# A decoder layer on one core: the weight folds of the prologue moved into self-attention, the first key inputs made ahead, gates moved to GpSimd

## The chip, the cores and the metric

The kernel runs on one core of one Trainium2 chip. The metric is the device time of one execution in microseconds. A profiled execution has a span (first to last instruction) and a time of its own, which is a little more than the span. Engine names: PE is TensorE (PEld its weight loads), DVE is VectorE, ACT is ScalarE, POOL is GpSimd, SP is SyncE, which only issues transfers here.

## The reference

Batch 128, sequence 64, width 128, all float32. Three blocks, each with a residual and a layer norm behind it:

```
x = layernorm(x + self_attention(x))        # 16 heads of 8, causal, spectrally scaled W_qkv, W_proj
x = layernorm(x + cross_attention(ctx, x))  # 16 heads of 64; keys and values from norm(ctx) and norm(x),
                                            # mask; output norm with its own gain
x = layernorm(x + experts(x))               # query -> 8 heads x (128 + 128) keys, best row and best key,
                                            # index clamped into a table of 2048 experts, relu gate
hidden = gelu(x W_in.T + sum_h (x . in_a[i_h]) g_h in_b[i_h])
out    = hidden W_out.T + sum_h (hidden . out_a[i_h]) g_h out_b[i_h]
```

The spectral scale of each of the two self-attention weights is sigma_param / (v W u2), with v and u2 from one step with the given vector u.

## The kernel before

Two batch rows make one pair, so there are 64 pairs, and each tile has 128 partitions. The program is three blocks with a barrier between them.

**Prologue** (in decoder_layer, up to L285). SP makes 15 loads of weights and constants. POOL makes constants, then one power (L191), then zeroes the two row buffers (L193). DVE and PE work out the spectral norms and DVE scales w_self (L225 to L229). PE makes three kinds of folded weights, 16 heads each, out of the tile factors: fold_a (query times key, L278, copied by ACT at L253), fold_b (value times output) and fold_g (expert query times expert keys, copied by DVE at L234). kv_gb, the gains laid out by halves, is copied by DVE at L243.

**Self-attention**, 64 pairs, a software pipeline in which each engine has an order written out in its function step(s). SP loads xqk_t (L367), x_t and x_row for a pair; PE projects queries and keys (L433) and values (L438), makes scores (L399, L404), transposes probabilities (L417), multiplies by values (L453) and projects (L391). DVE takes the row maximum (L576), subtracts it (L592), sums (L615), inverts (L622). ACT does the exponentials (L518), the copies out of PSUM (L474, L490, L501, L512) and POOL scales the probabilities (L555) and applies the norm (L548, into X).

**Cross-attention and experts**, one block, again 64 pairs with an order per engine. Of pair s in step s PE does: inputs_turn (transposes of kv, L822, and of the normed X of pair s-3, L826), queries in four groups (L839), scores (L850, L855), turn (L865), values (L873), output (L882); and for older pairs similarities (L891), expert_hidden (L900), expert_turn (L908), expert_out (L917). DVE takes maxima and sums for the softmax (L1193, L1201), the moments of both norms, the best row and key of each head (L1268, L1302, L1312), the index (L1331), the gates, and all sums over the gathered expert rows (L1371, L1390, L1401, L1434). The gates are four small operations in DVE's queue: gate_sum (L1323), gate_all (L1334), gate (L1342) and gate_out with its sum (L1351). POOL does the small powers for the norms (o_eps, L1122, for instance), half of the softmax scaling (L1143), the affine part of the key input (L1108, L1111) and the eight gathers of expert rows of a pair (L1155). The key input of a pair goes: two loads from ctx and two from X, moments on DVE (L1209, L1218), scales on POOL, norm on ACT (L957), affine on POOL, transposes on PE (L822).

An engine runs its queue in order. PSUM bank 5 holds one group of similarities at a time, so each L891 waits until DVE has read the previous group (L1276, or L1312 for the keys). PSUM bank 4 holds queries, the transposes and the output of cross-attention in turn, so L822 waits until DVE has read the output (L1234).

Of the kernel before, what the change touches and what calls it, by code (L numbers as in the profile page):

```python
# [5 lines left out]
ALU = mybir.AluOpType  # L6
# [7 lines left out]
P = 128  # L14
BATCH, SEQ, DIM = 128, 64, 128
PAIRS = BATCH // 2
EDGE = 10
HEADS = 16
# [39 lines left out]
def decoder_layer(nc, x, xT, ctx_in, mask, w_attn, u_attn, sig_qkv, sig_proj,  # L58
                  gains, wq_t, wk_t, wv_t, wout, ffn_wq, keys_t, w_in_last, w_out_last, table, out):
    with ExitStack() as stack:  # L60
# [32 lines left out]
        rows = [sb(f"rows{p}", [P, FH, TABLE]) for p in range(2)]  # L93

        GX, BX, GL, BL, GO, BO = range(6)

        consts_ready = sem("consts_ready")
        const_step = sem("const_step")
        rows_zeroed = sem("rows_zeroed")
        weights_in = sem("weights_in")  # L100
        self_in = sem("self_in")
        fold_in = [sem(f"fold_in{n}") for n in range(3)]
        norm_a = sem("norm_a")
        norm_row = sem("norm_row")
        norm_copied = sem("norm_copied")
        norm_sq = sem("norm_sq")
        norm_pow = sem("norm_pow")
        norm_c = sem("norm_c")
        norm_cb = sem("norm_cb")
        self_ready = sem("self_ready")  # L110
        fold_done = sem("fold_done")
        fold_a_copied = sem("fold_a_copied")
        fold_copied = sem("fold_copied")
        mask_in = sem("mask_in")
        mask_ready = sem("mask_ready")


        with ExitStack() as prep:
            def prep_sb(name, shape, dt=F32):
                return prep.enter_context(nc.sbuf_tensor(name, shape, dt))  # L120

            factors = prep_sb("factors", [P, 6, 8, DIM])
            rows_i = prep_sb("rows_i", [P, KEYS], mybir.dt.int32)
            mask_u8 = prep_sb("mask_u8", [P, SEQ], U8)
            u_self = prep_sb("u_self", [P, 4 * DIM])
            wu = prep_sb("wu", [P, 4 * DIM])
            a_self = prep_sb("a_self", [P, 2])
            row_self = prep_sb("row_self", [1, 4 * DIM])
            row_sq = prep_sb("row_sq", [1, 4 * DIM])
            norms = prep_sb("norms", [1, 4])  # L130
            norms_p = prep_sb("norms_p", [1, 4])
            powers = prep_sb("powers", [1, 4])
            sigmas = prep_sb("sigmas", [1, 2])
            c_row = prep_sb("c_row", [1, 2])
            c_all = prep_sb("c_all", [P, 2])

            block = prep.enter_context(nc.Block())

            def fold_ps(n):

                return bank[:, 2 + 2 * n:4 + 2 * n, 0:2 * DIM].rearrange("p e (c d) -> p e c d", c=2)

            @block.sync
            def _(sp):
                sp.dma_start(w_self[:, :], w_attn).then_inc(self_in, 16)
                sp.dma_start(u_self[:, :], u_attn.partition_broadcast(P)).then_inc(self_in, 16)
                sp.dma_start(sigmas[:, 0:1], sig_qkv.rearrange("(a n) -> a n", a=1)).then_inc(self_in, 16)
                sp.dma_start(sigmas[:, 1:2], sig_proj.rearrange("(a n) -> a n", a=1)).then_inc(self_in, 16)
                sp.dma_start(mask_u8[:, :], mask).then_inc(mask_in, 16)
                for n, w in enumerate((wq_t, wk_t, wv_t, wout, ffn_wq, keys_t)):  # L150
                    sp.dma_start(factors[:, n, :, :], w.rearrange("(c p) d -> p c d", p=P)).then_inc(fold_in[n // 2], 16)
                sp.dma_start(gb[:, :, :].rearrange("p a b -> p (a b)"), gains.partition_broadcast(P)).then_inc(weights_in, 16)
                sp.dma_start(hid_w[:, :], w_in_last).then_inc(weights_in, 16)
                sp.dma_start(out_w[:, :, :], w_out_last.rearrange("(c p) d -> p c d", p=P)).then_inc(weights_in, 16)
                sp.dma_start(last_row[:, :], table[LAST, :].partition_broadcast(P)).then_inc(weights_in, 16)
                sp.wait_ge(weights_in, 4 * 16)

            @block.gpsimd
            def _(pool):
                made = 0  # L160

                def settle(instruction):

                    nonlocal made
                    made += 1
                    instruction.then_inc(const_step, 1)
                    pool.wait_ge(const_step, made)

                settle(nc.gpsimd.memset(ident[:, :], 0.0))
                settle(nc.gpsimd.affine_select(out=ident[:, :], in_=ident[:, :], compare_op=ALU.not_equal, fill=1.0,  # L170
                                               base=0, pattern=[[-1, P]], channel_multiplier=1))
                settle(nc.gpsimd.iota(rows_i[:, :], pattern=[[-1, KEYS]], base=KEYS, channel_multiplier=0))
                settle(nc.gpsimd.memset(powers[:, 0:2], 0.5))
                settle(nc.gpsimd.memset(powers[:, 2:4], -0.5))
                settle(nc.gpsimd.memset(eps_t[:, :], EPS))
                settle(nc.gpsimd.memset(mhalf[:, :], -0.5))
                settle(nc.gpsimd.memset(mones[:, :], -1.0))
                settle(nc.gpsimd.memset(causal[:, :, :], 0.0))
                for b in range(2):
                    half = causal[SEQ * b:SEQ * b + SEQ, :, :]  # L180
                    settle(nc.gpsimd.affine_select(out=half, in_=half, compare_op=ALU.is_ge, fill=NEG, base=0,
                                                   pattern=[[0, 4], [-1, SEQ]], channel_multiplier=1))
                settle(nc.gpsimd.memset(head_of[:, :], 1.0))
                for j in range(4):
                    quad = head_of[32 * j:32 * j + 32, :]
                    settle(nc.gpsimd.affine_select(out=quad, in_=quad, compare_op=ALU.is_ge, fill=0.0, base=0,
                                                   pattern=[[-HD, 4]], channel_multiplier=1))
                    settle(nc.gpsimd.affine_select(out=quad, in_=quad, compare_op=ALU.is_ge, fill=0.0, base=HD - 1,
                                                   pattern=[[HD, 4]], channel_multiplier=-1))
                pool.wait_ge(norm_sq, 4)  # L190
                nc.gpsimd.tensor_tensor(norms_p[:, :], norms[:, :], powers[:, :], ALU.pow).then_inc(norm_pow, 1)  # L191
                for p in range(2):
                    nc.gpsimd.memset(rows[p][:, :, :].rearrange("p h c -> p (h c)"), 0.0).then_inc(rows_zeroed, 1)  # L193

            @block.vector
            def _(dve):
                nc.vector.memset(ones_row[:, :], 1.0).then_inc(consts_ready, 1)
                nc.vector.memset(onesb_row[:, :], 1.0).then_inc(consts_ready, 1)
                dve.wait_ge(const_step, 2)
                nc.vector.tensor_copy(identb[:, :], ident[:, :]).then_inc(consts_ready, 1)  # L200
                dve.wait_ge(const_step, 3)
                nc.vector.tensor_scalar(rev_row[:, :], rows_i[:, 0:XROWS], float(XROWS - KEYS), None,
                                        ALU.add).then_inc(consts_ready, 1)

                dve.wait_ge(self_in, 4 * 16)
                nc.vector.tensor_tensor(wu[:, :], w_self[:, :], u_self[:, :], ALU.mult).then_inc(norm_a, 1)
                dve.wait_ge(norm_a, 1)
                nc.vector.tensor_reduce(a_self[:, 0:1], wu[:, 0:3 * DIM], AX_X, ALU.add).then_inc(norm_a, 1)
                nc.vector.tensor_reduce(a_self[:, 1:2], wu[:, 3 * DIM:4 * DIM], AX_X, ALU.add).then_inc(norm_a, 1)
                dve.wait_ge(norm_row, 1)  # L210
                nc.vector.tensor_copy(row_self[:, :], bank[0:1, 0, :]).then_inc(norm_copied, 1)
                nc.vector.tensor_copy(norms[:, 0:2], bank[0:1, 1, 0:2]).then_inc(norm_sq, 1)
                dve.wait_ge(norm_copied, 1)
                nc.vector.tensor_tensor(row_sq[:, :], row_self[:, :], row_self[:, :], ALU.mult).then_inc(norm_sq, 1)
                dve.wait_ge(norm_sq, 2)
                nc.vector.tensor_reduce(norms[:, 2:3], row_sq[:, 0:3 * DIM], AX_X, ALU.add).then_inc(norm_sq, 1)
# [77 lines left out]
def self_attention(nc, bank, x, xT, X, w_self, ident, identb, causal, head_of, eps_t, mhalf, mones):  # L294

    with ExitStack() as stack:
# [65 lines left out]
        def _(sp):  # L362
# [18 lines left out]
            steps(step)  # L381

        @block.tensor
        def _(pe):
            def scores(n, r):

                if r.real():
# [1179 lines left out]
```

## Time and profile before

| | us |
|---|---|
| median of 3 runs (lowest, highest) | 1804.81 (1803.85, 1807.0) |
| profiled execution, its own time | 1806.86 |
| its span | 1805.1 |
| PE, DVE, ACT, POOL busy in the span | 1690.8, 1671.6, 1534.7, 1256.3 |
| mean granted TensorE clock | 0.969 of full |

Busy times are unions of the instructions of an engine. Matmuls are pipelined and their ends are modelled, so PE at 100% is not PE at its peak; the distance from the start of one group of matmuls to the start of the next says more. In a timeline row the number in front is the start in us from the span's start, the second the time that the merged instructions took, and the bracket tells how long the engine was idle before and what released it.

### The profile page before, as it was taken

The page shows a single profiled execution, that of the slowest core. Times are in us where ns is not written, and L with a number is a line of the kernel's source. Part 1 is how long each engine was busy: PE and PEld are TensorE (multiplying, and loading weights), DVE is VectorE, ACT ScalarE, POOL GpSimd, SP SyncE. Part 2 cuts the span into 40 slices and gives each one's busy share as a digit, 9 for nine tenths or more (in the row PEclk, how much of TensorE's full clock was granted, in tenths as well). Part 3 has the DMA queues.
Part 4 walks back from the last instruction along what each step waited for, and adds up shares of the span by engine and source line. Part 5 has one row for each costly group of instructions (what it writes and reads, how often), then busy time and mean ns, then how long its engine had stood idle before and what let it go on. Part 6 is the DMA issues. An engine that isn't in the chain of part 4 may idle for free.

```text
span 1805.1 us, 49416 instructions
## 1 busy us (share of the span) xinstructions
PE 1690.8 (94%) x13738; PEld 1302.6 (72%) x13738; DVE 1671.6 (93%) x7268; ACT 1534.7 (85%) x4806; POOL 1256.3 (70%) x2011
## 2 busy tenths in 40 slices
PE   4999999599999999999999999999999999999961
PEld 3677777477777777777777777777777777777730
DVE  4999999337999999999999999999999999999997
ACT  1888888388999999999999999999999999999932
POOL 3677777436777777777777777777777777777662
PEclk8999999799999999999999999999999999999975
DMA  4222222001111111111111111111111111111010
GB/s 117 55 65 62 61 62 63 21 8 28 26 28 31 28 25 26 40 33 32 28 33 33 35 32 32 30 32 33 32 30 32 35 32 29 30 35 27 22 24 17
DMA packets 131555, 65.07 MB, mean 36 GB/s; under 512 B 75392, under 2 KB 122880, under 8 KB 131284
## 3 DMA queue, kind: packets, MB, share of 16 engines
q1 hardware_dynamic: 90324, 34.13, 7.4%
q0 software_dynamic: 40960, 27.78, 6.2%
q8 instruction: 115, 1.88, 0.4%
q14 instruction: 156, 1.28, 0.2%
HBM read 227.03 MB, written 4.19 MB: 128 GB/s over the span
## 4 chain that ended last, share of the span: by engine, by line
PE 57%; DVE 12%; issue 5%; ACT 5%; SPq 1%; DMA 1%; POOL 1%; DVEq 0%; ACTq 0%; POOLq 0%
PE bank L839 11%; PE bank L891 9%; PE bank L873 9%; PE bank L855 9%; PE bank L882 9%; PE bank L865 5%; DVE prod L1401 2%; DVE bank L1390 2%; DVE key_y L1312 1%; PE bank L917 1%; DVE bank L1434 1%; PE bank L850 1%; PE bank L822 1%; PE bank L900 1%; ACT xprobs L1007 1%
## 5 line engine op out<-in xcount | busy, mean ns | idle before, releaser
L1155 POOL DMA_INDIRECT rows<-in_table,index x512 | 525.9, 1027 | 205.2 <-issue 138.9
L1007 ACT ACTIVATE xprobs<-bank,ntop 128x128 f32<-128x128 f32 x1024 | 357.0, 361 | 0.0
L855 PEld LDWEIGHTS bank<-kv_t,xq_t 128*128 128x128 f32 x2048 | 250.5, 193 | 61.6 <-issue 60.6
L839 PEld LDWEIGHTS bank<-kv_t,fold_a 128*128 128x128 f32 x2048 | 251.3, 194 | 41.7 <-ACT kv_t L986 39.7
L891 PE MATMUL bank<-fold_g,ex_t 128*128 128x512 f32 x512 | 269.4, 608 | 10.4 <-DVE row_hit L1276 5.6
L839 PE MATMUL bank<-kv_t,fold_a 128*128 128x128 f32 x2048 | 277.0, 279 | 1.8 <-ACT xq_t L997 1.3
L855 PE MATMUL bank<-kv_t,xq_t 128*128 128x128 f32 x2048 | 272.1, 276 | 0.0
L873 PE MATMUL bank<-xprobs_t,kv 128*128 128x512 f32 x512 | 264.6, 599 | 0.0
L1390 DVE SCALAR_TENSOR_TENSOR bank<-rows,lin_g,bank 128x256 f32<-128x256 f32 x512 | 246.1, 481 | 0.4
L882 PE MATMUL bank<-fold_b,z_t 128*128 128x128 f32 x2048 | 239.3, 275 | 0.7 <-ACT z_t L1033 0.7
L882 PEld LDWEIGHTS bank<-fold_b,z_t 128*128 128x128 f32 x2048 | 233.8, 192 | 1.5 <-ACT z_t L1033 1.5
L1007 ACT ACTIVATION_READ_ACCUMULATOR xprobs<-bank,ntop 128x1 f32 x1024 | 208.3, 203 | 0.0
L1401 DVE CUSTOM_DVE_ANT_0 prod<-act_h,rows 128x256 f32<-128x256 f32 x512 | 191.1, 420 | 2.2 <-ACT act_h L1044 0.2
L1193 DVE TENSOR_REDUCE ntop<-bank 128x4 f32<-128x512 f32 x256 | 173.7, 678 | 18.7 <-PE bank L855 18.6
L997 ACT ACTIVATE xq_t<-bank 128x512 f32<-128x512 f32 x256 | 149.6, 584 | 41.5 <-PE bank L839 41.5
L555 POOL TENSOR_TENSOR probs<-probs,inv 128x1024 f32<-128x1024 f32 x64 | 121.7, 1902 | 83.6 <-DVE inv L622 83.6
L1434 DVE SCALAR_TENSOR_TENSOR bank<-rows,lout_g,bank 128x128 f32<-128x128 f32 x512 | 176.1, 344 | 1.1
L865 PEld LDWEIGHTS bank<-ident,xprobs 128*128 128x128 f32 x1024 | 123.9, 141 | 67.2 <-issue 35.2
L1143 POOL TENSOR_TENSOR xprobs<-xprobs,xinv 128x512 f32<-128x512 f32 x128 | 133.0, 1039 | 54.4 <-DVE xinv L1201 47.7
L1016 ACT ACTIVATE xprobs<-xprobs,xinv 128x128 f32<-128x128 f32 x512 | 161.9, 389 | 0.0
L1033 ACT ACTIVATE z_t<-bank 128x512 f32<-128x512 f32 x256 | 150.6, 588 | 4.8 <-PE bank L873 4.7
L865 PE MATMUL bank<-ident,xprobs 128*128 128x128 f32 x1024 | 153.8, 273 | 0.4 <-ACT xprobs L1016 0.4
(161 smaller groups left out, 3795.0 us busy)
## 6 DMA issues: line engine op xcount, KB each, us to landing
x_t<-in_xT SPq DMA_DIRECT2D x128, 64.0 KB, 2.1
rows<-in_table,index POOLq DMA_INDIRECT x512, 2.8
xqk_t<-in_xT SPq DMA_DIRECT2D x64, 64.0 KB, 2.1
x_row<-in_x SPq DMA_DIRECT2D x64, 64.0 KB, 2.3
kv_in<-in_ctx SPq DMA_DIRECT2D x128, 32.0 KB, 2.1
kv_in<-X SPq DMA_DIRECT2D x128, 32.0 KB, 1.9
result<-result SPq DMA_DIRECT2D x64, 64.0 KB, 1.5
factors<-in_wq_t SPq DMA_DIRECT2D x1, 512.0 KB, 4.5
```

The lines of the kernel that those rows point to most:

```text
L839: last = nc.tensor.matmul(q_ps[:, h * P:(h + 1) * P], fold_a[:, 4 * c + h, :], x_tokens, start=True, stop=True)
L855: last = nc.tensor.matmul(ps[:, i, :], q_t[n.slot][:, b, h:h + 2, :].rearrange("p h q -> p (h q)"), kv_t[n.slot][:, b, :], start=False, st ...
L865: last = nc.tensor.transpose(turned_ps[:, i * P:(i + 1) * P], probs[u % 2][:, i, :], ident[:, :])
L873: nc.tensor.matmul(z_ps, kv[n.slot][:, u % 2, :], probs_t[u % 2][:, :], start=True, stop=True).then_inc(z_done, 1)
L882: last = nc.tensor.matmul(y_ps, z_t[n.slot][:, h, :, :].rearrange("p b q -> p (b q)"), fold_b[:, h, :], start=(h == 0), stop=(h == HEADS - 1))
L891: nc.tensor.matmul(sims_ps, x_t[n.slot][:, :], fold_g[:, 4 * c:4 * c + 4, :].rearrange("p h k -> p (h k)"), start=True, stop=True).then_in ...
L1007: nc.scalar.activation(probs[u % 2][:, i, :], scores_ps[u % 2][:, i * P:(i + 1) * P], ACT.Exp, bias=ntop[u % 2][:, i:i + 1], accum_out=tot ...
L1155: nc.gpsimd.indirect_dma_start(out=rows[n.slot][:, h, :], out_offset=None, in_=table, in_offset=bass.IndirectOffsetOnAxis(ap=index[n.slot] ...
L1193: nc.vector.tensor_reduce(ntop[u % 2][:, :], scores_ps[u % 2].rearrange("p (i k) -> p i k", i=4), AX_X, ALU.max, negate=True).then_inc(top ...
L1390: nc.vector.scalar_tensor_tensor(hid_ps[:, 0:FFN], weights, lin_g[:, h:h + 1], hid_ps[:, 0:FFN], ALU.mult, ALU.add).then_inc(hidden_step, 1)
L1401: nc.vector.tensor_tensor_reduce(prod[:, h, :], act_h[:, :], rows[n.slot][:, h, A_OUT:A_OUT + FFN], 1.0, 0.0, ALU.mult, ALU.add, lout[:, h ...
L1434: nc.vector.scalar_tensor_tensor(e_resid[n.slot][:, :] if h == FH else out_ps[:, 0:DIM], weights, lout_g[:, h:h + 1], out_ps[:, 0:DIM], AL ...
```

## The change

There is no prologue block any more. Everything that it did stands at the head of the self-attention block's queues or inside its steps:

- SP first loads w_self, u_self, the two sigmas and the factors of fold_a (wq_t and wk_t), then the mask, and goes on to its steps. The other loads follow inside steps: gains at step 6, hid_w and out_w at 7, last_row at 8, eight loads that lay out kv_gb (instead of DVE's copies) at 10 to 17, the key input of pairs 0 and 1 at 14 to 21, and the other four factors in 16 parts of 128 KB at 22 to 37.
- PE does the matmuls of the norms, the first half of fold_a, the broadcast of the scales, the second half of fold_a, and starts its steps once both halves are copied and w_self is scaled. fold_b and fold_g come in four groups of eight matmuls in scores() for the steps 60 to 63. Each group uses the same two banks, and is copied by ACT in one operation of 128x1024.
- POOL zeroes v_blocks (before: DVE) and zeroes the row buffers only when w_self has been scaled.
- The moments, scales, norm and affine part of the key input of pairs 0 and 1 are done in self-attention steps 24 to 52, and left out of the second block (KV_AHEAD = 2).
- The gates: POOL does gate_sum, gate_in, gate_all, gate and gate_out as five operations (function gates) at the head of its step, ahead of the gathers; DVE keeps one sum (gate_last). best_x and best_y get two buffers.
- The orders of all four engines in the second block are written anew. The index of a pair is made early in its step on DVE; on PE, similarities 2 and 3, expert_turn and expert_hidden stand elsewhere; gelu and out_norm come a little later on ACT.

```diff
+            folds(0, 0, fold_ps[1])
+            pe.wait_ge(norm_c, 2)
...
+            nc.tensor.matmul(bank[:, 1, 0:2], ones_row[:, :], c_row[:, :], start=True, stop=True).then_inc(norm_cb, 1)
+            folds(0, 1, fold_ps[2])
+            pe.wait_ge(fold_copied, 2)
+            pe.wait_ge(self_ready, 3)
...
+                f = n.t - PAIRS
+                if 0 <= f < 4:
+                    pe.wait_ge(shifted, PAIRS)
+                    pe.wait_ge(fold_copied, 2 + f)
+                    pe.wait_ge(fold_in[1 + f // 2], 8 * 16)
+                    folds(1 + f // 2, f % 2, fold_ps[0])
...
             def step(s):
                 spread(s.at(2))
                 q_copy(s.at(2))
                 copy_heads(s.at(-2))
+                late_fold_copy(s.at(2))
                 exps(s.at(1))
                 v_copy(s)
                 turn_copy(s.at(-1))
+                if s.t in (34, 46):
+                    kv_norm((s.t - 34) // 12)
...
+            def gates(n):
+                pool.wait_ge(tops_y_done, 2 * (n.t + 1))
+                nc.gpsimd.tensor_tensor(gate_sum[:, :], best_x[n.slot][:, :], best_y[n.slot][:, :], ALU.add).then_inc(gate_sum_done, 1)
+                pool.wait_ge(index_done, n.t + 1)
+                nc.gpsimd.tensor_scalar(gate_in[:, :], index[n.slot][:, :], float(LAST) - 0.5, None,
+                                        ALU.is_le).then_inc(gate_in_done, 1)
...
             def step(s):
+                gates(s.at(-4))
+                kv_affine(s)
+                out_scale(s.at(-3), 1)
+                out_scale(s.at(-2), 0)
+                scale(s.at(-1), 2)
+                bias_x(s.at(-2))
+                gather(s.at(-4), (0, 1, 2))
+                gather(s.at(-4), (3, 4, 5))
+                gather(s.at(-4), (6, 7))
+                kv_scales(s.at(1))
                 scale(s, 0)
                 result_scale(s.at(-6))
```

DVE's new step, from its head to the sums over the gathered rows (pair s-3 gets its index, s-4 its hidden sums, s-5 its result):

```
louts(-5, 6 7)  result_aggregate(-6)  lout_last(-5)  invert(0, 0)  tops(0, 1)  key_tops(-3, 3)  resid_start(-5)
lout_gates(-5)  key_places(-3, 3)  resid_sum(-5, 0)  out_aggregate_2(-2)  route_2(-3)  resid_sum(-5, 1)
gate_last(-4)  resid_sum(-5, 2)  lins(-4)  ...  lin_gates(-4)  out_moments(-1)  resid_sum(-5, 4)  out_gain(-1)
```

## Rows read from the trace of the kernel before

**Rows 1.** Stretches: us, busy us of each engine (instructions), granted clock, DMA share, GB/s.
```profile
0.00:20.00 20.00, 7.29 (x42) 4.86 (x42) 6.42 (x17) 2.89 (x4) 14.25 (x27) 1.00 0.88 237
...
340.00:360.00 20.00, 12.94 (x66) 11.52 (x67) 2.42 (x9) 7.45 (x26) 6.17 (x13) 0.61 0.05 12
...
440.00:1690.00 1250.00, 1246.45 (x8282) 974.92 (x8281) 1241.29 (x6132) 1155.11 (x3765) 927.95 (x1446) 1.00 0.12 31
60.00:300.00 240.00, 231.06 (x3799) 171.64 (x3797) 231.11 (x383) 212.73 (x545) 179.93 (x325) 1.00 0.26 62
```

**Rows 2.** Timeline of PE in the second block: four of its 64 inputs_turn.
```profile
416.86 0.38 PE L822 MATMUL bank<-ident,kv 128*128 128x128 f32 x2
...
1603.46 0.41 PE L822 MATMUL bank<-ident,kv 128*128 128x128 f32 x2
...
1624.95 0.41 PE L822 MATMUL bank<-ident,kv 128*128 128x128 f32 x2
...
1646.90 0.41 PE L822 MATMUL bank<-ident,kv 128*128 128x128 f32 x2 [0.36 <-DVE o_row L1234]
```

**Rows 3.** Timeline of the prologue, and the first matmul of self-attention.
```profile
9.15 1.23 PE L278 MATMUL bank<-factors 64*128 64x128 f32 x8 [0.99 <-DMA factors<-in_wk_t]
...
11.50 10.36 POOL L193 MEMSET rows<- 128x6144 f32 x2
...
11.75 0.15 DVE L221 TENSOR_TENSOR c_row<-c_row,sigmas 1x2 f32<-1x2 f32 x1
...
18.30 3.64 DVE L225 TENSOR_SCALAR w_self<-w_self,c_all 128x128 f32<-128x128 f32 x1
...
22.00 0.27 DVE L229 TENSOR_SCALAR w_self<-w_self,c_all 128x128 f32<-128x128 f32 x1
...
34.17 1.23 PE L433 MATMUL bank<-xqk_t,w_self 128*128 128x128 f32 x4 [4.99 <-DMA xqk_t<-in_xT]
```

**Rows 4.** Self-attention: one load and the matmul behind it (timeline), and the DMA view.
```profile
80.88 0.43 SPq L367 DMA_DIRECT2D xqk_t<-in_xT  x1
...
84.37 0.68 PE L433 MATMUL bank<-xqk_t,w_self 128*128 128x128 f32 x4
...
xqk_t<-in_xT SPq DMA_DIRECT2D x64, 64.0 KB, 2.1
```

**Rows 5.** Timeline: the end of self-attention and the start of the second block.
```profile
320.76 1.06 ACT L518 ACTIVATE probs<-probs 128x1024 f32<-128x1024 f32 x1 [0.84 <-DVE probs L592]
...
327.11 0.28 ACT L512 ACTIVATE heads_out_t<-bank 128x128 f32<-128x128 f32 x1 [0.77 <-PE bank L453]
...
328.86 1.02 ACT L474 ACTIVATE probs_t<-bank 128x1024 f32<-128x1024 f32 x1 [1.47 <-PE bank L417]
...
330.65 0.28 ACT L512 ACTIVATE heads_out_t<-bank 128x128 f32<-128x128 f32 x1 [0.77 <-PE bank L453]
...
334.50 0.45 POOL L548 TENSOR_SCALAR X<-resid,rstd,mean_shift 128x128 f32<-128x128 f32 x1
...
339.05 0.49 DVE L1209 BATCH_NORM_STATS2 kv_stats<-kv_in 128x6 f32<-128x128 f32 x2 [6.24 <-DMA kv_in<-X]
...
343.81 0.69 PE L822 MATMUL bank<-ident,kv 128*128 128x128 f32 x2 [12.32 <-POOL kv L1111]
```

**Rows 6.** Groups by form, 1000 to 1400 us: busy us, mean ns, idle before.
```profile
L1122 POOL TENSOR_TENSOR o_eps<-o_mv,eps_t 128x1 f32<-128x1 f32 x36 | 6.8, 188 | 27.1 <-DVE o_mv L1232 27.1
...
L1351 DVE SCALAR_TENSOR_TENSOR gate_out<-index,gate_all 128x8 f32<-128x8 uint32 x18 | 4.2, 235 | 0.0
...
L1323 DVE TENSOR_TENSOR gate_sum<-best_x,best_y 128x8 f32<-128x8 f32 x18 | 2.9, 160 | 0.0
```

**Rows 7.** Waits of POOL, 440 to 1690 us: total, times, longest.
```profile
POOL o_eps L1122 <- DVE o_mv L1232: 90.2, 58, 2.7
```

**Rows 8.** Timeline of the end: the last index, and the first sum over its rows.
```profile
1769.87 0.17 DVE L1331 TENSOR_TENSOR index<-row_base,key_y 128x8 uint32<-128x8 f32 x1
...
1782.71 0.29 DVE L1371 CUSTOM_DVE_ANT_0 prod<-bank,rows 128x128 f32<-128x128 f32 x1 [3.11 <-DMA rows<-in_table,index]
```

More of the change, by code:

```diff
@@ L288, in decoder_layer @@
-        self_attention(nc, bank, x, xT, X, w_self, ident, identb, causal, head_of, eps_t, mhalf, mones)
+        kvi = KvInput(sb, sem)
+        self_attention(nc, bank, x, xT, X, w_self, ident, identb, causal, head_of, eps_t, mhalf, mones,
+                       w_attn, u_attn, sig_qkv, sig_proj, mask, gains, wq_t, wk_t, wv_t, wout, ffn_wq, keys_t,
+                       w_in_last, w_out_last, table, ones_row, rev_row, key_mask, kv_gb, gb, fold_a, fold_b, fold_g, hid_w,
+                       out_w, last_row, rows, ctx_in, kvi)
@@ L296, in self_attention @@
+def self_attention(nc, bank, x, xT, X, w_self, ident, identb, causal, head_of, eps_t, mhalf, mones,
+                   w_attn, u_attn, sig_qkv, sig_proj, mask, gains, wq_t, wk_t, wv_t, wout, ffn_wq, keys_t,
+                   w_in_last, w_out_last, table, ones_row, rev_row, key_mask, kv_gb, gb, fold_a, fold_b, fold_g, hid_w,
+                   out_w, last_row, rows, ctx_in, kvi):
     with ExitStack() as stack:
@@ L512, in copy_heads, with fold_copy, late_fold_copy @@
                 nc.scalar.activation(heads_out_t[:, :], pv_ps, ACT.Copy).then_inc(heads_copied, 1)
+            def fold_copy(count, kind, half, banks):
+                act.wait_ge(fold_done, count + 1)
+                nc.scalar.activation((fold_a, fold_b, fold_g)[kind][:, 8 * half:8 * half + 8, :]
+                                     .rearrange("p (c e) d -> p e c d", e=2), banks, ACT.Copy,
+                                     scale=XH ** -0.5 if kind == 0 else 1.0).then_inc(fold_copied, 1)
+            for half in range(2):
+                fold_copy(half, 0, half, fold_ps[1 + half])
+            def late_fold_copy(n):
+                f = n.t - PAIRS
+                if 0 <= f < 4:
+                    fold_copy(2 + f, 1 + f // 2, f % 2, fold_ps[0])
             def exps(n):
@@ L518, in exps, with kv_norm @@
                 nc.scalar.activation(probs[n.t % 3][:, :, :], probs[n.t % 3][:, :, :], ACT.Exp).then_inc(exp_done, 1)
+            def kv_norm(t):
+                act.wait_ge(kv_shift_done, t + 1)
+                wait(act, kv_gained, t)
+                for b in range(2):
+                    nc.scalar.activation(kv_hat[:, b, :], kv_in[t][:, b, :], ACT.Identity, bias=kv_shift[:, b:b + 1],
+                                         scale=kv_rstd[:, b:b + 1]).then_inc(kv_hat_done, 1)
             def step(s):
@@ L1058, in step @@
             def step(s):
+                q_copy(s.at(1), 0)
+                exps(s, 3)
+                q_copy(s.at(1), 1)
+                turn_copy(s, 2)
+                z_copy(s, 1)
+                scale(s, 3)
+                gelu(s.at(-4))
+                q_copy(s.at(1), 2)
+                act_copy(s.at(-4))
+                exps(s.at(1), 0)
+                turn_copy(s, 3)
+                z_copy(s, 2)
                 q_copy(s.at(1), 3)
```

642 lines of the change are left out of this document (330 added, 312 removed).

## The prediction

> **What bounds the kernel now.** I read the stretches first. From 440 to 1690 us PE is busy 1246 of 1250 us and DVE 1241, ACT 1155, POOL 928 [rows 1]: two engines are full, so busy time alone doesn't say which one sets the step. The starts of L822, one per pair, do: 1603.46 to 1624.95 is 21.49 us, a step in which PE's groups follow each other without a gap that matters; the next is 21.95, and the excess stands in the row as a wait for DVE (o_row) [rows 2]. From 416.86 to 1646.90 there are 57 steps, mean 21.58 [rows 2]. So PE's own matmuls set 21.49 of it, and a late DVE adds about 0.09. No reordering takes PE under 21.49 here. What can be won at large lies at the edges: the 34.17 us ahead of the first self-attention matmul [rows 3], the hole between the blocks (PE waits 12.32 us for the first key input [rows 5]), and the end, where DVE waits 3.11 us for the last gather [rows 8]. Self-attention has DVE and PE both at 231 of 240 us [rows 1], so what is put into it is partly paid for.
>
> **The start.** Before, 18.30 minus 11.90 (end of L221) is lost because PE's broadcast of the scales is queued behind folds whose factors are still landing, then the first scaling takes 3.64 us against 0.27 for the same shape at 22.00 [rows 3], then come most of the 48 fold matmuls, their copies, a barrier and a load. After: c_row is unchanged at 11.9 (its inputs are the first loads, as before). PE has by then done half of fold_a (16 records from 9.15; eight took 1.23 [rows 3], so 2 to 2.4 us, done at 11.4). Broadcast and copy: 0.9 us (an estimate, some three quarters of that 1.23 group), 12.8; three scalings of 0.3 to 0.4: 13.8. PE goes on with the second half 12.5 to 14.6, ACT copies it (128x1024 from PSUM, 1.02 [rows 5]) by 15.7. First L433 at 15.9 instead of 34.17: **-18.3**. The loads for it no longer queue behind 3 MB. Bounds: 14.5 if the second half is done sooner, 19 if the factors of fold_a or a queue are late: -19.7 to -15.
>
> The row buffers' zeroing (5.2 us each, two in 10.36 [rows 3]) waits until w_self is scaled and is then beside PSUM work of the first steps only, and done by 24.5, before POOL's first scaling of probabilities; nothing. Row 18.30 is what it costs when it isn't moved: DVE ends exactly where POOL's second memset ends (21.9).
> By the Trainium skill, SBUF — State Buffer, section "SBUF: two separate sides", the port pair that DVE and GpSimd share is locked for a whole instruction, and the loser blocks. The trace agrees at 18.30. This rule speaks against the gates on POOL too; see the rivals.
>
> **Loads and key input in self-attention.** A load of xqk_t issued at 80.88 with 2.1 us to landing is there at 83.0, and PE takes it at 84.37: 1.4 us of slack [rows 4]. An extra issue of 0.43 to 0.6 us in SP's queue, and at 237 GB/s [rows 1] 0.5 us of transfer for a 128 KB part, are just inside it; the 384 KB of gains and of last_row take 1.6 us each and aren't; steps 14 to 17 have two extra issues. I take 3 us (bounds 0 and 10: 31 steps at 0.3). Key input of two pairs: DVE 0.49 for the moments [rows 5] and some 0.25 for the aggregate, on a full engine, twice 0.75; ACT and POOL each push one step by about half a microsecond, twice. 3 us (bounds 1 and 4). Together **+6**.
>
> **The late folds.** They stand in PE's queue ahead of values(), and their copies in ACT's queue ahead of exps(63) and of the turn copies, so they are in series with the drain, which is a chain. Fold 0 can only start at the last shift (about 320.8); eight matmuls 2 us, copy 1.1, so exps(63) and the turn copy behind it, 320.76 before [rows 5], start some 3.5 later. A step of the drain before is 327.11 to 330.65, 3.54 us [rows 5]. After, its chain is: heads copy 0.3, projection 0.5, folds 2.1, fold copy 1.1, turn copy 1.05, values 0.75, and hops 0.5 to 1: 6.6 us, for two steps +6.1 to 6.5. The fourth fold lies beside the last norm and its copy ends 0.5 later. **+10.5**. Bounds: 4 if ACT and PE had room that I don't see, and 16 if the clock falls to its lower level during the last three groups (the granted clock was 0.61 at 340 to 360 [rows 1]) and each takes 2 us more.
>
> **The first key input.** X of pair 63 is done at 334.95, and the next block's queues begin at about 335.3. PE started at 343.81 [rows 5]. With kv of pairs 0 and 1 ready it starts at once: **-8.5**. Pair 2's input is loaded then and needed two steps later; hidden. Bounds -9 and -7. If the clock stays up because PE is idle for a shorter time, up to 5 more; I don't count it.
>
> **The gates.** DVE loses four operations of 160 to 235 ns [rows 6] and keeps one; pipelined, that is 0.3 to 0.6 us of a 21.5 us step. This is no gain by itself, as PE sets the step; it can only take away DVE's lateness, 0.09 a step over 60 steps, 5.4 us. y_read (o_row), which PE waited for, now has fewer DVE operations ahead of it. POOL gets five operations of 0.19 and hops, 1.2 to 1.5 us, and idles 5.5 us of a step now (322 us over 58 steps [rows 1]), 1.55 of these waiting for o_mv alone [rows 7]; the rest is mostly the gap ahead of each gather. It has room, though about 1 us only. Queued behind the gates' wait for the index are out_scale (needed by ACT's out_norm, which was moved later) and the gathers (the index is made some 5 us earlier). On PE, similarities 3 now comes about a microsecond earlier and waits for DVE's four index searches: my count of both queues leaves 0.1 to 0.3 us there. **-4** for the loop (bounds -5.4 and +18, the latter if PE waits 0.3 us in each step).
>
> **The end.** The last index comes at about 1765.5 instead of 1769.87 (it is now ahead of the hidden sums), the gates hold the gathers up by 1.5, so the wait that ended at 1782.71 [rows 8] ends 2.5 to 3 earlier. Three more residual sums (0.26 each) now lie behind it, +0.8; four DVE-bound steps are 0.3 shorter each. **-3** (bounds -6 and +2).
>
> **Sum:** -18.3 + 6 + 10.5 - 8.5 - 4 - 3 = -17.3. The profiled execution took 1806.9 (span 1805.1 and 1.8 outside), so 1789.6 for one like it. It was 2.05 us above the median of the runs shown, so against these 1787.5; I say **1788**.
>
> **Rivals.**
> - *The folds are hidden in the drain* and DVE's lateness goes: the drain costs 2 instead of 10.5: about 1779. For it: all engines have gaps in the drain. Against: the copies are in ACT's queue ahead of what the chain waits for. 0.15.
> - *The moved work is dearer*: spread loads delay PE at 31 steps (+7 over my term) and the folds run at the lower clock (+3 to 5): about 1798. For it: self-attention has no free engine. 0.17.
> - *The new order makes PE wait for DVE* at similarities 3, 0.4 us a step: -4 becomes +24, 1816; it decides from 0.3 us a step on, where the whole gain is gone. For it: DVE was 99% busy, and the slack at this place is smaller than before. Against: DVE's total work falls, and the other waits for it get easier. 0.08 for slower than before, 0.05 for something between (1800 to 1808).
> - *The gates on POOL block DVE.* Mechanism as at 18.30: a DVE operation with SBUF operands waits for the end of a POOL one. Five of 0.19 give at most 0.95 us a step, 57 us in all; DVE works on PSUM operands half of the time and has 0.3 to 0.6 us of new slack, so a quarter of it counts at most: +14, 1802. 0.04. This is the rule of the Trainium skill, SBUF — State Buffer, "Who interferes with whom". Against it stands that POOL is busy for 928 of 1250 us already [rows 1] without DVE's step being longer than 21.58.
>
> **How the numbers follow.** My forecast has 0.51 (1782 to 1795), the rivals the rest. The range 1777 to 1801 leaves out the slow cases and a tail below. A measurement of this kernel tells about 0.2% from no change, 3.6 us: faster below 1801.2. Faster: 0.51 + 0.15 + 0.16 = 0.82; same 0.09; slower 0.09.
>
> **What would show it.** Right: the first L433 near 16 us; the steps of self-attention still 4.3 to 4.4 us apart; a drain of some 6.5 us per pair with ACT waiting for PE's folds; the first kv transpose right behind the barrier; steps of the second block at 21.49 with hardly a wait for o_row; a last gather wait that ends 2 to 3 us earlier, counted from the last L822. Wrong: PE waits for key_y ahead of the similarities in the middle of the loop, steps above 21.6; a drain as short as before; many waits for xqk_t in the first half of self-attention.

## The result, and the profile after

The changed kernel takes 1792.37 us (median of 4 runs, 1790.68 to 1794.37), the kernel before, run beside it, 1805.90 us (4 runs, 1803.85 to 1808.55): ratio 0.9924, 95% interval 0.9911 to 0.9938, so 13.5 us faster. The profiled execution took 1794.37 us with a span of 1792.6, against 1806.9 and 1805.1 before, so the spans, on which the account below is kept, differ by 12.5 us.

I cut both spans at the same landmarks: the first query and key matmul, the last row maximum of self-attention, the first SP transfer and the first L909 (L822 before) of the second block, its fifth and its last. All times are us.

| stretch | before | after | difference | forecast |
|---|---|---|---|---|
| ahead of the first query and key matmul | 34.17 | 16.09 | -18.1 | -18.3 |
| self-attention, to the last row maximum | 284.01 | 294.47 | +10.5 | +6 |
| drain, to the second block's first transfer | 17.07 | 26.48 | +9.4 | +10.5 |
| to the first kv transpose | 8.56 | 0.03 | -8.5 | -8.5 |
| first four pairs of the second block | 73.05 | 71.99 | -1.1 | with the loop |
| its other 59 steps | 1273.03 | 1270.97 | -2.1 | -4 |
| from the last kv transpose to the end | 115.21 | 112.57 | -2.6 | -3 |

The stretches of the kernel after, with the columns of [rows 1] (self-attention, drain, loop):
```profile
16.00:312.00 296.00, 270.45 (x4348) 199.80 (x4348) 266.58 (x438) 246.37 (x633) 213.93 (x366) 1.00 0.28 70
312.00:338.00 26.00, 16.21 (x210) 13.38 (x198) 7.21 (x19) 10.20 (x17) 12.73 (x33) 0.72 0.05 14
440.00:1690.00 1250.00, 1248.59 (x8294) 972.63 (x8293) 1240.12 (x5912) 1154.14 (x3770) 1013.49 (x1737) 1.00 0.12 31
```
PE is busy for 91% of self-attention where it was 96% [rows 1] (93% over the same 60 to 300 us as there). In the loop PE has become denser by 2 us, DVE is as full as before although it lost its gates, and POOL has the 85 us more that it was given.

The start, timeline of the kernel after, which answers to [rows 3]:
```profile
9.22 2.08 PE L326 MATMUL bank<-factors 64*128 64x128 f32 x16 [0.58 <-DMA factors<-in_wk_t]
...
13.00 0.16 DVE L644 COPY c_all<-bank 128x2 f32<-128x2 f32 x1 [0.68 <-PE bank L335]
...
13.19 0.28 DVE L646 TENSOR_SCALAR w_self<-w_self,c_all 128x128 f32<-128x128 f32 x1
...
14.00 10.38 POOL L560 MEMSET rows<- 128x6144 f32 x2 [2.04 <-DVE w_self L650]
...
16.09 1.22 PE L395 MATMUL bank<-xqk_t,w_self 128*128 128x128 f32 x4 [1.12 <-ACT fold_a L484]
```
The scaling that took 3.64 us at 18.30 takes 0.28 at 13.19, and the zeroing begins when the last scaling is done. PE's last wait before its first projection is for the second fold copy, as the forecast had it.

Self-attention: waits of PE, 16 to 312 us (total, times, longest), then a stretch of the timeline with one late load.
```profile
PE bank L395 <- DMA xqk_t<-in_xT: 14.4, 22, 1.8
```
```profile
45.67 0.47 SPq L300 DMA_DIRECT2D x_row<-in_x  x1
46.17 0.43 SPq L260 DMA_DIRECT2D gb<-in_gains  x1
46.65 0.43 SPq L287 DMA_DIRECT2D xqk_t<-in_xT  x1
49.12 1.69 SPq L294 DMA_DIRECT2D x_t<-in_xT  x2
50.60 0.68 PE L395 MATMUL bank<-xqk_t,w_self 128*128 128x128 f32 x4 [1.28 <-DMA xqk_t<-in_xT]
```
The same wait stood at 8.8 us, 7 times, in self-attention before, and 5.0 of that was the very first load [rows 3], so 3.8 in 6 later ones. Of the 14.4 us now, 11.7 fall ahead of 164 us, in the first half, which the forecast had named as a sign of being wrong.

The drain, timeline of the kernel after, which answers to [rows 5]:
```profile
313.59 1.16 PE L326 MATMUL bank<-factors 64*128 64x128 f32 x16
...
314.80 1.02 ACT L484 ACTIVATE fold_b<-bank 128x1024 f32<-128x1024 f32 x1 [2.31 <-PE bank L326]
...
319.04 0.28 ACT L480 ACTIVATE heads_out_t<-bank 128x128 f32<-128x128 f32 x1 [0.78 <-PE bank L415]
...
325.08 0.28 ACT L480 ACTIVATE heads_out_t<-bank 128x128 f32<-128x128 f32 x1 [1.20 <-PE bank L415]
...
327.27 2.08 PE L326 MATMUL bank<-factors 64*128 64x128 f32 x16
...
329.40 1.02 ACT L484 ACTIVATE fold_g<-bank 128x1024 f32<-128x1024 f32 x1 [4.04 <-PE bank L326]
330.32 1.02 ACT L442 ACTIVATE probs_t<-bank 128x1024 f32<-128x1024 f32 x1
331.39 1.08 PE L415 MATMUL bank<-probs_t,v_blocks 128*32 128x64 f32 x32 [2.04 <-ACT probs_t L442]
332.54 0.28 ACT L480 ACTIVATE heads_out_t<-bank 128x128 f32<-128x128 f32 x1 [1.20 <-PE bank L415]
...
337.07 0.66 PE L909 MATMUL bank<-ident,kv 128*128 128x128 f32 x2 [1.38 <-PEq L135]
```
The heads copies are 6.04 and 7.46 us apart where they were 3.54 [rows 5]. The chain can be followed through the rows at 327: PE's fold, ACT's copy of it, the turn copy behind that, the values, the heads copy. The same fold takes 1.16 us at 313.59 and 2.08 at 327.27: the granted clock is 0.97 of the full 2.4 GHz from 312 to 324 us and 0.50, that is 1.2 GHz, from 327 to 337; the fall lies in a stretch in which PE was idle (2.62 us, to 323.94). Of the four folds, the last two ran at the lower level. At 337.07 the second block starts with no wait for key input.

The loop and the end: PE's wait for o_row, 440 to 1690 us, and two groups of POOL by form, 1000 to 1400 us, which answer to [rows 2, 6, 7]; then the timeline of the end, for [rows 8].
```profile
PE bank L909 <- DVE o_row L1343: 1.1, 3, 0.4
```
```profile
L1209 POOL TENSOR_TENSOR o_eps<-o_mv,eps_t 128x1 f32<-128x1 f32 x38 | 7.2, 190 | 3.7 <-DVE o_mv L1341 3.7
L1244 POOL TENSOR_SCALAR gate_in<-index 128x8 f32<-128x8 uint32 x19 | 4.8, 253 | 7.7 <-DVE index L1440 7.7
```
```profile
1680.03 0.38 PE L909 MATMUL bank<-ident,kv 128*128 128x128 f32 x2
...
1755.06 0.17 DVE L1440 TENSOR_TENSOR index<-row_base,key_y 128x8 uint32<-128x8 f32 x1
...
1769.88 0.29 DVE L1464 CUSTOM_DVE_ANT_0 prod<-bank,rows 128x128 f32<-128x128 f32 x1 [0.33 <-DMA rows<-in_table,index]
```
A step of the loop without waits takes 21.50 us (21.49 before). The wait for the last gather ends 89.85 us after the last kv transpose; before, that was 92.82 (1782.71 less 1689.89).

### The profile page after: what moved, and what is told of

The parts are those of the page before. It is cut to its first block, busy times and chain, and to the rows that moved or that the text cites. A ratio compares the mean times of both kernels' runs of the same rounds, so it can differ in the third digit from the quotient of the medians.

```text
span 1792.6 us, 49787 instructions
## 1 busy us (share of the span) xinstructions
PE 1689.6 (94%) x13738; PEld 1298.9 (72%) x13738; DVE 1654.9 (92%) x6993; ACT 1536.4 (86%) x4808; POOL 1347.9 (75%) x2333
## 4 chain that ended last, share of the span: by engine, by line
PE 71%; DVE 5%; issue 2%; ACT 1%; POOL 1%; DMA 0%; DVEq 0%; POOLq 0%; ACTq 0%
PE bank L926 12%; PE bank L978 12%; PE bank L969 12%; PE bank L942 12%; PE bank L960 11%; PE bank L952 6%; PE bank L1004 1%; PE bank L937 1%; PE bank L987 1%; PE bank L909 1%; DVE bank L1484 1%; DVE bank L1528 1%; PE bank L995 1%; DVE key_y L1421 1%; ACT xprobs L1094 1%
## 5 line engine op out<-in xcount | busy, mean ns | idle before, releaser
L926 PEld LDWEIGHTS bank<-kv_t,fold_a 128*128 128x128 f32 x2048 | 256.3, 193 | 71.8 <-ACT kv_t L1073 39.7
L1094 ACT ACTIVATION_READ_ACCUMULATOR xprobs<-bank,ntop 128x1 f32 x1024 | 215.5, 210 | 0.0
L1112 ACT ACTIVATE xprobs_t<-bank 128x512 f32<-128x512 f32 x256 | 152.4, 595 | 1.0 <-PE bank L952 1.0
```

Source lines behind the costliest of these rows:

```text
L926: last = nc.tensor.matmul(q_ps[:, h * P:(h + 1) * P], fold_a[:, 4 * c + h, :], x_tokens, start=True, stop=True)
L1094: nc.scalar.activation(probs[u % 2][:, i, :], scores_ps[u % 2][:, i * P:(i + 1) * P], ACT.Exp, bias=ntop[u % 2][:, i:i + 1], accum_out=tot ...
```

## The experiments

Nine kernels ran, each beside runs of the kernel before; the first four with one set of them (before: 1807.22 us), the next three with a second (1807.09), the last two with a third (1807.98). Each ratio is to its own set; that of the changed kernel is 0.9924. Where I speak of a difference to the changed kernel, it is one of landmarks in profiled executions, one for each kernel. How far such a difference can be trusted shows in the kernels that share a stretch: the self-attention of the changed kernel stands unchanged in those of runs 2, 6, 7, 8 and 9 and takes 292.30 to 294.54 us in them, against 294.47 in the changed kernel itself. A difference of self-attention is good to some 2 us.

**1. The extra issues moved behind the xqk_t load.** In SP's step, the weights, gains, key input and factor parts stood behind x_row, so ahead of the next step's xqk_t; now they stand behind the xqk_t of their own step:
```
                 n = s
                 if n.real():
                     ... load xqk_t
+                if 6 <= s.t < 9: weights(s.t)
+                ... kv_gain_part, kv_load, factor_part
                 ... x_t of s.at(-1), x_row of s.at(-4)
-                if 6 <= s.t < 9: weights(s.t)
-                ... kv_gain_part, kv_load, factor_part
```


> Changed kernel with one edit: the extra loads of a step stand right behind the load of xqk_t, ahead of SP's wait for v_blocks (SP idled there for 2.8 us of a 4.3 us step in the kernel before), and no longer between x_row and the next xqk_t. Theory A (the self-attention grew by 10.5 us, from 284.0 to 294.5 between the first query/key matmul and the last maximum, because the extra issues delay xqk_t: PE waited for it 22 times, 14.4 us): the stretch falls to 286 to 289, the waits for xqk_t to under 5 us, the whole time by 6 to 8 us. Theory B (the growth is the work of the key input on the full engines DVE and ACT, and transfers that share the DMA engines): the stretch stays within 2 us of 294.5.

Measured: 1785.69 us, ratio 0.9882 (0.9867 to 0.9897). Self-attention takes 286.44 us, 8.0 less than the changed kernel; every other stretch is within 0.2 us of it. The same wait as above, 16 to 312 us:
```profile
PE bank L395 <- DMA xqk_t<-in_xT: 5.2, 13, 0.8
```
The loads, and of them the place of the issues in SP's queue, are 8 of the 10.5 us (6 to 8 against all kernels that share that self-attention; run 3, with the same edit, has 286.18). The bytes and their number are the same in both.

**2. The fold copies of the drain on DVE.** The four copies leave ACT's queue and stand at the end of DVE's step:
```
-                late_fold_copy(s.at(2))      (ACT, ahead of exps)
+                late_fold_copy(s.at(5))      (DVE, behind invert)
```


> Changed kernel with one edit: the four late fold groups are copied out of PSUM by DVE, at the end of its steps 59 to 62, and not by ACT ahead of the exponentials and the turn copies; the matmuls stay where they are. Theory A (the copies in ACT's queue put folds in series with the drain): from the last maximum to the next block 18 to 20 us instead of 26.5 (17.1 before the change), the whole time 6.5 to 8.5 us less. Theory B (the matmuls ahead of values() on PE are what costs, at the lower clock 2 us each): 24 us or more, the whole at most 2.5 us less.

Measured: 1784.31 us, ratio 0.9869 (0.9854 to 0.9884). The drain takes 18.35 us instead of 26.48. Its timeline:
```profile
314.21 0.28 ACT L480 ACTIVATE heads_out_t<-bank 128x128 f32<-128x128 f32 x1 [0.77 <-PE bank L415]
314.87 1.16 DVE L716 COPY fold_b<-bank 128x1024 f32<-128x1024 f32 x1
...
317.94 0.28 ACT L480 ACTIVATE heads_out_t<-bank 128x128 f32<-128x128 f32 x1 [1.49 <-PE bank L415]
...
320.90 0.28 ACT L480 ACTIVATE heads_out_t<-bank 128x128 f32<-128x128 f32 x1 [0.91 <-PE bank L415]
```
The heads copies are 3.73 and 2.96 us apart, so the series through ACT was what the folds cost; PE's four groups of 16 fold matmuls are nearly hidden, as the drain is only 1.3 us longer than before the change. The 8.1 us that went include the clock: all four folds take 1.16 us here, where the last two took 2.08. The whole is 10 us faster; 2.2 of these are a shorter self-attention (292.30), which the edit does not touch.

**3. Both.** 

> Both edits of the two runs before it together. If the two costs are separate and both theories A hold: 13 to 16 us less than the changed kernel, so about 1777 to 1780 (0.984 of the kernel before). If SP's delays only hide behind something else, or the drain only shifts its wait into the next block, less than 9.

Measured: 1777.46 us, ratio 0.9835 (0.9821 to 0.9848), the fastest kernel here: 29.8 us ahead of the kernel before and 16 ahead of the changed one by ratio. Self-attention 286.18, drain 18.36: the two gains add up.

**4. Key input not ahead.** `KV_AHEAD = 0`, and the eight loads and the work on pairs 0 and 1 go from self-attention back to the second block.

> Changed kernel without the key input ahead: loads, moments, scales, norm and affine part of pairs 0 and 1 are back in the second block (KV_AHEAD 0). Theory A (they cost 3 us in self-attention and save 8.5 at the block's start): the stretch from the first query/key matmul to the last maximum is 2 to 4 us shorter, PE waits 12 us again at the start of the block (8.5 us later), the whole 4.5 to 6.5 us slower than the changed kernel. Theory B (they cost as much as they save, because DVE, ACT and SP are full there): the stretch 7 us or more shorter, the whole within 1.5 us of the changed kernel.

Measured: 1799.75 us, ratio 0.9961 (0.9945 to 0.9976). Self-attention gets 4.7 us back (289.80) and the hole before the first kv transpose returns (8.45): making the input ahead costs 4.7 and saves 8.5. With the loads in their better place (run 1), self-attention is only 2.4 us above that of before, so most of the 4.7 is again late loads and 2.4 bounds what the work itself costs. Its size shows where no load disturbs it: from the projection of pair 38 to that of pair 50, behind the last extra load, it is 52.30 us both before the change and in this run, and 53.69 to 53.92 in the changed kernel and all the other runs. So the work that falls there costs 1.4 to 1.6 us.

**5. Without the factor parts.**
```
-                if 22 <= s.t < 38:
-                    factor_part(2 + (s.t - 22) // 4, (s.t - 22) % 4)
```


> The changed kernel without the sixteen loads of the late factors, steps 22 to 37 of self-attention; the folds of the drain (half of the key fold, all of the gain fold) are made from the first query fold's factors instead, so these two weights have other values and nothing else is left out. Theory A (each extra issue between the x_row load and the next xqk_t load delays the queries of its step, so the +10.5 us of the self-attention stretch are spread over the steps that carry an issue): between 120 and 192 us the waits of the query and key matmul for xqk_t fall from 5.2 us to about 2.2, which is what they are with all extras moved; the stretch falls by 2.5 to 4 us, the time by 2 to 4 us. Theory B (what moving the extras won came from the weights and the gain at steps 6 to 17 alone, or from a different phase of the queue): the waits in that window stay near 5 us and the time within 1 us of the changed kernel.

Measured: 1790.04 us, ratio 0.9910 (0.9894 to 0.9926); self-attention 291.38, 3.1 us less. The waits of PE, 120 to 192 us, of the changed kernel and of this one:
```profile
PE bank L395 <- DMA xqk_t<-in_xT: 5.2, 6, 1.1
```
```profile
PE bank L392 <- DMA xqk_t<-in_xT: 1.2, 4, 0.4
```
Theory A: the sixteen steps with a factor part cost 3.1 us, 0.19 each. Seen by themselves, from the projection of pair 22 to that of pair 38, they take 74.07 us in the changed kernel and 72.95 to 74.92 in the other runs with these loads in this place; it is 70.98 here, 71.39 in run 1 and 71.56 before the change. Of run 1's 8.0 the 3.1 leave 4.9 for the other fifteen, 0.33 each, where four steps have two extra issues and the gains and the last row are larger.

**6. The second block of before behind the new start.** Orders, gates and gathers as before the change, only the key input of pairs 0 and 1 still made ahead.

> The changed kernel's prologue and self-attention, and behind them the whole second block of the kernel before: its orders on all engines, the gates on DVE, the gathers in the same step as before; only the first two key inputs still come from self-attention. Theory A (the new orders with the gates on GpSimd give the loop and the end their gain: fill -1.1, loop -2.1, end -2.6): fill, loop and end return to 73, 1273 and 115 us, and the time is 4 to 6 us above the changed kernel's. Theory B (these differences come from elsewhere, the clock or the state in which self-attention leaves the block): fill, loop and end stay within 1 us of the changed kernel's and so does the time.

Measured: 1795.74 us, ratio 0.9941 (0.9928 to 0.9955), some 3 us above the changed kernel by ratio, with overlapping intervals. Neither theory holds whole. The end takes 114.86 us, 2.3 more than in the changed kernel, as A said. But the first four pairs and the loop take 71.86 and 1270.39 us, as little as in the changed kernel, with the orders of before. So neither the gates nor the new orders are needed for the 3.1 us that fill and loop lost; and as the same second block takes 1273.03 us in one profiled execution and 1270.39 in the other, a difference of 2.1 in the loop can't be put down to them. The fill's part goes with the clock, and not with the key input: the first step of the block takes 18.14 us before the change, at a mean granted clock of 0.67, and 16.95 here at 0.70; in run 4, without key input ahead, it is 17.14 at 0.71, and in runs 2 and 9, with it, 17.72 and 17.76 at 0.67. The lower level lasts until 11.9 us behind the block's first kv transpose before the change, and until 10.1 us behind it here. In the loop, DVE's waits for a key input load fell from 2.9 us (7) to 1.5 (5), PE's for o_row from 3.1 (10) to 2.0 (7); in the changed kernel PE's are 1.1 (3).

**7. The gates back on DVE in the new order.**
```
-                gates(s.at(-4))            (POOL: five operations)
-                gate_last(s.at(-4))        (DVE: one reduction)
+                gate_floor(s.at(-4)), route_3(s.at(-4)), route_4(s.at(-4))     (DVE; the sum behind route_2)
```


> The changed kernel's orders kept, but the gates back on DVE: the sum and the floor, then the two gates, four short DVE operations per block and step where the changed kernel has one reduction there and five on GpSimd. Theory A (the gain of loop and end is the gates' move: DVE loses about 0.3 us of work per step, and o_row comes sooner): the 3 us come back, loop at 1273 us and end at 115, the time 2 to 5 us above the changed kernel's. Theory B (it is the new order alone, the routing done earlier and the gathers later, and DVE has room in its waits): loop and end stay within 1 us of the changed kernel's. Theory C (the rival of the prediction, GpSimd and DVE block each other, and the gates on GpSimd cost something): faster than the changed kernel by over 1 us.

Measured: 1841.09 us, ratio 1.0186 (1.0172 to 1.0200): 47 us slower than the changed kernel by ratio. A's direction, at fifteen times its size. A step of the loop takes 22.28 us instead of 21.50. Stretch of the loop (the means behind the sum are over the three parts in which it was read), then two groups of DVE by form, both 440 to 1690 us:
```profile
sum 1250.00, PE 1214.36 PEld 937.92 DVE 1241.76 ACT 1118.81 POOL 915.61; mean PE 404.79 PEld 312.64 DVE 413.92 ACT 372.94 POOL 305.20
```
```profile
L1432 DVE SCALAR_TENSOR_TENSOR gate<-index,gate_all 128x8 f32<-128x8 uint32 x56 | 29.9, 535 | 0.0
...
L1413 DVE TENSOR_TENSOR index<-row_base,key_y 128x8 uint32<-128x8 f32 x56 | 21.0, 375 | 0.0
```
DVE is at 99% still, PE no longer: DVE sets the step. Two operations have grown: the gate product was 157 ns before and is 535, the index was 164 (136 in the changed kernel) and is 375. The timeline says why:
```profile
1005.22 0.73 POOL L1191 TENSOR_TENSOR kv<-kv_hat,kv_gb 128x256 f32<-128x256 f32 x1
...
1005.27 0.35 DVE L1524 SCALAR_TENSOR_TENSOR bank<-rows,lout_g,bank 128x128 f32<-128x128 f32 x1
...
1005.62 0.36 DVE L1413 TENSOR_TENSOR index<-row_base,key_y 128x8 uint32<-128x8 f32 x1
...
1006.03 0.72 POOL L1194 TENSOR_TENSOR kv<-kv,kv_gb 128x256 f32<-128x256 f32 x1
...
1006.24 0.54 DVE L1432 SCALAR_TENSOR_TENSOR gate<-index,gate_all 128x8 f32<-128x8 uint32 x1
```
Each of the two DVE operations ends when the POOL operation beside it does, within 0.03 us (1005.98 to 1005.95, 1006.78 to 1006.75). Both read two operands from SBUF. The residual sum at 1005.27, which has one of its operands in PSUM, took its usual 0.35 us beside the same POOL operation. PE waits for o_row 56 times, 35.6 us in all. Counted from one start to the next, the step's 0.79 us of extra DVE time are 0.46 for that product, 0.23 for the index, 0.22 for the three other gate operations, less 0.12 for the reduction that is gone.

**8. The gate products later.** In the kernel of run 7, both products moved 3 us on in DVE's order, to where POOL idles:
```
-                route_3(s.at(-4))   resid_sum(s.at(-5), 2)   route_4(s.at(-4))
+                lin_last(s.at(-4))  route_3(s.at(-4))  resid_sum(s.at(-5), 3)  route_4(s.at(-4))
```


> The kernel of the run with the gates back on DVE, with the two gate products moved some 3 us later in DVE's order, from behind the first residual sums to behind the inner products of the hidden layer, where GpSimd does nothing (it idled there for 2.8 us). Theory A (a short DVE operation on SBUF stands until a GpSimd operation that is under way ends: there the gate product took 535 ns and ended with GpSimd's second affine of the key input, against 157 ns in the kernel before): the product falls to about 0.16 us, the step of the loop from 22.28 us to 21.85 to 22.0, the time from 1841 us to some 1820 to 1826. The index, which took 375 ns under the first affine, is not moved and stays long. Theory B (DVE is full in the new order, and what it got back is simply its work, wherever it stands): the step stays within 0.1 us of 22.28, the time at 1836 to 1843 us.

Measured: 1839.64 us, ratio 1.0180 (1.0161 to 1.0199), not distinct from run 7. The group of the product:
```profile
L1432 DVE SCALAR_TENSOR_TENSOR gate<-index,gate_all 128x8 f32<-128x8 uint32 x56 | 8.6, 154 | 0.0
```
The product is short again, as A said, so the stall was POOL's. The step is still 22.23 us, as B said. Counted from one start to the next, most of the 0.39 that the product gave back came again beside it: 0.17 more at the residual sums, one of which now waits between the products, and 0.17 more ahead of lin_gates, which stands right behind them (5.1 us of it, over 56 steps, are recorded as idle). The run shows the stall and not its price; this edit changed two things.

**9. The zeroing not held back.**
```
-            pool.wait_ge(self_ready, 3)
             for p in range(2):
                 nc.gpsimd.memset(rows[p] ...)
```


> The changed kernel, where GpSimd's zeroing of the row buffers (two of 5.2 us) does not wait for the three scalings of the self-attention weights but starts right behind the norms' powers, near 12 us. Theory A (those DVE scalings stand until the GpSimd operation under way has ended, as the 3.64 us one of the kernel before, which ended with the second zeroing): the first scaling starts near 13.2 us and ends only at 17.1 or, if the second zeroing gets in ahead of the others, 22.3; the first query and key matmul comes 4 to 9 us later than the 16.09 us of the changed kernel, and the time rises by as much. Theory B (3.64 us was the first-use cost of the instruction or of the operand, not of the zeroing): the scalings take 0.3 us each as now, the start and the time stay within 1 us.

Measured: 1800.75 us, ratio 0.9961 (0.9947 to 0.9975). The first query and key matmul comes at 22.55 instead of 16.09, and that is all of it (the span grew by 6.3). Timeline:
```profile
11.68 10.37 POOL L559 MEMSET rows<- 128x6144 f32 x2
...
12.95 9.17 DVE L645 TENSOR_SCALAR w_self<-w_self,c_all 128x128 f32<-128x128 f32 x1
13.15 9.10 DVE L647 TENSOR_SCALAR w_self<-w_self,c_all 128x256 f32<-128x256 f32 x1
22.18 0.27 DVE L649 TENSOR_SCALAR w_self<-w_self,c_all 128x128 f32<-128x128 f32 x1
```
A 0.28 us operation stood for 9.17 us, through both zeroings, while the copy from PSUM ahead of it (12.76, 0.16 us) passed. One wait of POOL, which looks like order for its own sake, is worth 6.5 us of the 18.1 that the start gained.

## Why the prediction was right, and where it was off

The time was forecast at 1788 us with 1777 to 1801, and is 1792.4 (or 1791 against the same runs as the forecast, at the measured ratio). The account of the edges was right; one term was too small.

- **The start** (-18.3, measured -18.1): the order of events came as forecast, first projection at 16.09 for 15.9. Run 9 shows the part that rested on the zeroing. By the Trainium skill, SBUF — State Buffer, section "SBUF: two separate sides", DVE and GpSimd share a port pair that one of them holds for a whole instruction; the 9.17 us agree, and say more, since the DVE operation wasn't let in between two GpSimd instructions either.
- **Loads and key input in self-attention** (+6, measured +10.5): this is the step that was mis-sized, and in it the half for the loads, 3 us. Runs 1 and 5 put the loads at 8 (of them 3.1 for the factor parts), 5 over the term; what is left for the key input's work is at most 2.4, and 1.4 to 1.6 can be seen (run 4), against 3. The error was to read the slack from one load. At 80.88 the load was issued 3.5 us ahead of its matmul [rows 4]; over all pairs of the kernel before, the median from issue to matmul is 3.11, which leaves 1.0 of slack behind the 2.1 us to landing, not 1.4. An extra issue takes 0.43 to 0.6 of that, two take nearly all, and some issues are far longer (below). 31 steps at 0.3, my upper bound of 10, was nearer than the term.
- **The late folds** (+10.5, measured +9.4): the serial chain was right, steps of 6.04 and 7.46 us for 6.6, and run 2 undoes it: 8.1 us gone when the copies leave ACT's queue. That the clock might fall in the last groups was in the bounds and not in the term; it did in two folds, 0.9 us each, so at the upper level it would have been some +7.6, an estimate.
- **The first key input** (-8.5, measured -8.5): run 4 gives it back by itself, and run 6, with the old second block behind it, keeps it.
- **The gates** (-4, measured -3.1): the size was near, and that was in part luck. 1.1 of it is the fill, where the clock was up sooner, and not the gates. In the loop the forecast's mechanism can be seen, PE's waits for o_row fall by the 2.0 us that the loop gains, but it takes no gates and no new orders: run 6 has a loop as short without either. Nor is it so that taking the gates off DVE is no gain by itself: run 7 shows that in the new order, which costs DVE time elsewhere (from 600 to 1050 us the sums of the hidden rows take 3.34 us a step, from one start to the next, for 3.11 before), they are what keeps DVE's step under PE's, for 0.78 us a step. In the old order they are free. The move to GpSimd pays for the new order; together they bring nothing that can be told from run 6 in the loop.
- **The end** (-3, measured -2.6): the gather wait ends 2.97 us earlier, and run 6 gives 2.3 of it back with the old orders.

The rivals: the folds were not hidden, though run 2 shows that they can be. Of the dearer moved work, the first half came (4.5 us over the term for self-attention, not 7); of the second, two folds did run at the lower clock, yet the drain stayed below its term. PE didn't wait for DVE at similarities 3, and POOL's gates didn't hold up DVE: no DVE group of the loop got longer by more than 0.05 us an operation. The rule behind that last rival is real here all the same, at other places (runs 7 and 9), and narrower than "a DVE operation with SBUF operands". By the Trainium skill, SBUF — State Buffer, section "Who interferes with whom", a DVE instruction outside the two-port modes must have both inputs in SBUF, and GpSimd's must read SBUF, for the two to meet. The timeline of run 7 agrees: the index and the gate product stood, the residual sum with an operand in PSUM didn't. The same section of the Trainium skill counts tensor_scalar among the operations that can enter the two-port modes. That would cover run 9, where GpSimd only writes; no row shows the mode.

What stays open: why the loop is 2.6 us shorter in run 6 too, with the orders of before (one profiled execution of each kernel doesn't tell a shorter wait for a load from chance), and what the two stalls of run 7 cost by themselves, since no run had them away without another wait in their place.

## What to carry to other kernels

Work that is moved beside a full stage is priced by the queue that it enters: put extra loads behind the next load that is due and not ahead of it, and extra copies on the engine that isn't in the chain, here worth some 8 us each with no other change. Read the slack of a repeated load from all its repetitions, not from one. When two engines are full at once, an order and a split of work between them have to be judged together: here each half of the move is visible only with the other undone.

## What the runs showed of the hardware

- An issue of 64 KB on SP's queue takes 0.43 to 0.47 us as a rule, but now and then much longer: the two issues of x_t in one row take 0.89 us at 44.73 and 1.69 at 49.12 in the changed kernel, 1.86 at 48.99 in run 1.
- A DVE operation on SBUF operands stood for 9.17 us behind two zeroings of GpSimd, and two of 0.14 to 0.16 us grew to 0.38 and 0.54 beside GpSimd operations of 0.73 us, while one with an operand in PSUM kept its 0.35 (run 7). And GpSimd was busy for 1013 of 1250 us in the changed kernel with no such growth, and the product was back at 0.15 us when it was moved (run 8): what counts is what stands at the same moment, and not GpSimd's share of the time.
